# GNN layer kernel: query-row zeros issued by SyncE, sums stored one column later, count products in halves

**Profiler page.** How to read it: one execution, slowest core, us unless ns; L and a number is a source line. 1 busy time by engine, 2 the same in 40 slices (tenths; PEclk the granted TensorE clock), 3 DMA queues, 4 the chain that set the end, 5 groups by cost and what they waited for, 6 DMA issues and landing times. The chain is left out here.

```text
span 5743.9 us, 46208 instructions
## 1 busy us (share of the span) xinstructions
PE 3715.3 (65%) x13468; PEld 2446.7 (43%) x13468; DVE 4526.4 (79%) x7904; ACT 1444.1 (25%) x4020; POOL 3507.9 (61%) x3626
## 2 busy tenths in 40 slices
PE   2777777986666626999997444444444444444899
PEld 1655666873444415666665111112111111112666
DVE  8787888989366626888865899999999999997434
ACT  1333333333333323323321111111111111111422
POOL 3777777777777775433312777777777777775100
PEclk9855555555555557999998677777777777777999
DMA  3544444444433332211113888888888888886200
GB/s 87 159 152 153 149 150 159 145 151 150 150 108 101 111 114 63 68 62 63 60 42 120 260 284 277 287 280 279 287 278 280 284 278 284 282 278 199 66 20 26
DMA packets 328279, 968.57 MB, mean 169 GB/s; under 512 B 84476, under 2 KB 124101, under 8 KB 315994
## 3 DMA queue, kind: packets, MB, share of 16 engines
q0 software_dynamic: 198672, 578.35, 32.8%
q1 hardware_dynamic: 80970, 211.35, 10.4%
q10 hardware_dynamic: 48384, 175.92, 7.9%
HBM read 670.63 MB, written 294.73 MB: 168 GB/s over the span
## 5 line engine op out<-in xcount | busy, mean ns | idle before, releaser
L1803 POOL DMA_INDIRECT big<-keys_values,idx x1674 | 1587.4, 948 | 509.9 <-issue 508.4
L596 POOL DMA_INDIRECT big<-in_edge_attr,big x1568 | 1521.6, 970 | 610.1 <-issue 459.4
L2032 PE MATMUL bank<-big,ident 128*128 128x512 f32 x1674 | 949.0, 732 | 1159.7 <-DVE big L1883 1124.2
L909 PE MATMUL bank<-big,ident 128*128 128x128 f32 x2976 | 1124.9, 481 | 525.4 <-ACT bank L957 507.1
L2032 PEld LDWEIGHTS bank<-big,ident 128*128 128x128 f32 x1674 | 388.2, 239 | 1720.0 <-DVE big L1883 1228.7
L909 PEld LDWEIGHTS bank<-big,ident 128*128 128x128 f32 x2976 | 737.5, 307 | 835.1 <-ACT bank L957 719.6
L957 ACT ACTIVATE bank<-bank,big 128x128 f32<-128x128 f32 x1485 | 508.0, 342 | 1259.9 <-PE bank L909 1255.2
L1905 DVE TENSOR_TENSOR big<-big,bank 128x1536 f32<-128x1536 f32 x279 | 479.5, 1746 | 120.4 <-DMA big<-keys_values,idx 120.4
L648 DVE TENSOR_TENSOR big<-big,bank 128x1024 bf16<-128x1024 bf16 x400 | 484.4, 1211 | 97.6 <-PE bank L855 97.1
L1910 DVE TENSOR_REDUCE big<-big 128x48 f32<-128x1536 f32 x279 | 486.2, 1743 | 0.0
L1915 DVE TENSOR_TENSOR big<-big,bank 128x1536 f32<-128x1536 f32 x279 | 476.9, 1736 | 0.0
(11 more groups left out here) (357 smaller groups left out, 4571.8 us busy)
## 6 DMA issues: line engine op xcount, KB each, us to landing
running_sums<-big ACTq DMA_DIRECT2D x196, 512.0 KB, 2.9
running_attention<-big SPq DMA_DIRECT2D x46, 1632.0 KB, 7.5
queries_by_row<-big ACTq DMA_DIRECT2D x139, 512.0 KB
big<-queries_by_row SPq DMA_DIRECT2D x46, 1536.0 KB, 8.7
big<-keys_values,idx POOLq DMA_INDIRECT x1674, 3.8
big<-in_edge_attr,big POOLq DMA_INDIRECT x1568
keys_values<-big SPq DMA_DIRECT2D x5, 1792.0 KB, 6.8
big<-x_after_layer SPq DMA_DIRECT2D x7, 896.0 KB, 5.5
```

The costliest lines, as they stand in the source:

```text
L596: pool.indirect_dma_start(out=z.rows[:, r, k, :], out_offset=None, in_=w["edge_attr_128"][:, :], in_offset=bass.IndirectOffsetOnAxis(ap=z. ...
L909: pe.matmul(sum_of(k), lhsT=m.ident[:, :], rhs=z.rows[:, r, k, :], start=False, stop=True, skip_group_check=True).then_inc(s_sum, 1)
L1803: pool.indirect_dma_start(out=kv[:, r, k, :], out_offset=None, in_=t["kv"][:, :], in_offset=bass.IndirectOffsetOnAxis(ap=m.idx2[:, c:c + 1 ...
L2032: mm = pe.matmul(bank[pair % 4][:, :], lhsT=m.ident[:, :], rhs=kv[:, b % RINGK, i * S + j:(i + 1) * S + j + 1:S, D:KW], start=(j == 0), st ...
```

**Starting point.**

| what | value |
|---|---|
| median of 3 runs | 5744.88 us (5744.24 to 5754.06) |
| the profiled execution, its own time | 5745.57 us |
| its span | 5743.9 us |
| attribute stage: first and last gather (L596) start | 99.1 and 2141.0 us |
| first gather of the node stage (L1198) | 2166.9 us |
| PE, VectorE, ACT, POOL busy over the span | 65%, 79%, 25%, 61% |
| granted TensorE clock, mean of the span | 0.72 |

**Computes.**

```python
in_deg = jnp.minimum(jax.ops.segment_sum(ones, dst, num_segments=num_nodes), MAX_IN_DEGREE - 1)
out_deg = jnp.minimum(jax.ops.segment_sum(ones, src, num_segments=num_nodes), MAX_OUT_DEGREE - 1)
edge_proj = edge_attr @ W_sum + b_sum
sum3d = jax.ops.segment_sum(edge_proj, src, num_segments=num_nodes)
...
return x + z_in[in_deg] + z_out[out_deg] + cent_term + vor_term + sum3d
...
q = (h @ Wq + bq).reshape(n, HEADS, HEAD_DIM) * scaling
s = jnp.einsum('ehd,ehd->eh', q[row], k[col])
```

**Patch.** It has three parts.

1. The zeros of `queries_by_row` are issued by SyncE instead of ACT. SyncE waits for the same thing as before (both halves of batch b copied) before the b-th piece. Since its queue is in order, the 140 pieces stand at fixed places between its other duties: 20 ahead of the keys of the second part, 52 ahead of those of the third, 28 ahead of the tables, the last 40 behind them.
2. ACT issues the store of batch b-1 behind the carry of the second column of batch b, where it stood behind the copy in the first column.
3. `add_count` yields in the middle of its eight products. PE does the second four behind the next column, and begins no new piece of the shadow work before them in that column.

```diff
+CLEARED = (0, 20, 72, 100)
...
         load_node_inputs(sp, f, w)
+        qz = t["qrow"][0:ROWS, :].rearrange("(p k) d -> p (k d)", p=P)
+
+        def clear_queries(first, end):
+            for b in range(first, end):
+                sp.wait_ge(s_copied, 2 * b + 2)
+                part = slice(b * 1024, min((b + 1) * 1024, RP * D))
+                sp.dma_start(qz[:, part], z.zeros[:, 0:part.stop - part.start]).then_inc(s_zero, 16)
+
         for h in range(1, NP1):
+            clear_queries(*CLEARED[h - 1:h + 1])
             sp.wait_ge(s_lkey, h)
             store_keys(sp, t, later[h - 1], h, s_lkeys)
             sp.wait_ge(s_lkeys, 16 * (h + 1))
             load_places(sp, t, z, h, s_lt1)
+        clear_queries(CLEARED[NP1 - 1], CLEARED[NP1])
         sp.wait_ge(s_tab, 1)
...
+        clear_queries(CLEARED[NP1], ZEROS)
         sp.wait_ge(s_key, 1)
...
+        sp.wait_ge(s_zero, 16 * ZEROS)
...
             for j in range(GB):
                 part = sum(u * GB + j >= cut for cut in EDGE_CUT[1:NP1]) if k == 0 else 0
+                if j == GB // 2:
+                    yield HALF
                 mm = pe.matmul(bank[4 + k][:, part * 64:part * 64 + HI], lhsT=z.onehots[r].lo[:, :, j],
...
-                while placed < len(due) and due[placed] <= RATE * (c + 1) / GB:
-                    next(work)
+                if begun == HALF:
+                    begun = next(work)
+                while placed < len(due) and due[placed] <= RATE * (c + 1) / GB and begun != HALF:
+                    begun = next(work)
                     placed += 1
...
             act.dma_start(into[part][:, c:c + GB, :], z.rows[:, b % RING1]).then_inc(s_st[b % RING1], 16)
-            if b < ZEROS:
-                part = slice(b * 1024, min((b + 1) * 1024, RP * D))
-                act.dma_start(qz[:, part], z.zeros[:, 0:part.stop - part.start]).then_inc(s_zero, 16)
...
                 if k == 0 and b:
                     copy_half(b - 1, 1)
+                if k == 1 and b:
                     store(b - 1)
...
-        act.wait_ge(s_zero, 16 * ZEROS)
```

More of the change, by code:

```diff
@@ L64 @@
 READY = -1.0
+HALF = "half"
 RATE = 8.2
@@ L872, in shadow @@
                     for u in range(counted, counted + COUNTS_PER_TURN[h - 1]):
-                        add_count(u)
+                        yield from add_count(u)
                         yield
@@ L900, in shadow @@
                 yield
-        work, placed = shadow(), 0
+        work, placed, begun = shadow(), 0, None
         for b in range(B1 - DIRECT):
@@ L925, in scalar @@
         into = [t["sums"][P * at:P * (at + n), :].rearrange("(p k) f -> p k f", p=P) for at, n in zip(PART_START, PART_COLS)]
-        qz = t["qrow"][0:ROWS, :].rearrange("(p k) d -> p (k d)", p=P)
         act.wait_ge(s_sum, 2)
```

**After the run.** Change in run time: -0.85%.

| | before | after |
|---|---|---|
| median | 5747.12 us (4 runs, 5744.24 to 5754.06) | 5698.66 us (4 runs, 5696.37 to 5704.97) |
| profiled execution, its own time | 5745.57 us | 5699.72 us |
| span | 5743.9 us | 5698.0 us |
| last gather (L596, now L598) starts | 2141.04 us | 2093.8 us |

The ratio is 0.9915, 95% interval 0.9903 to 0.9926: 48 us less. Forecast was 5705, with a range of 5698 to 5722; the median lies at its lower edge. The mean granted clock of TensorE was 0.712 in the profiled execution, 0.723 before, so the gain isn't a faster clock. Two executions further down, one of the kernel before (9531 us) and one with the store six columns later (5885 us), had a lower granted clock than all others (0.37 and 0.66) and are left out.

What follows compares the result with a forecast made beforehand. POOL's gathers, held by waits for the store of the sums, bound the attribute stage: 43.5 us winnable less 3 us of remaining wait gives 40.5, so 5745.6 - 40.5 = 5705 us, range 5698 to 5722.

Steps and rivals of the forecast that it cites:

- The bound: Attribute stage: POOL's gathers, held by waits for the store of the sums; 43.5 us can be won.
- The zeros: Their issue on ACT delays a due carry by 0.45 us a batch; moving 140 issues to SyncE saves 63 us.
- The rival from the Trainium skill: DMA transfers, not their issue, are what counts, so nothing would be won: 5746; chance 0.04.
- The store behind the second carry: At a batch's store on ACT: moving it takes away 1.29 - 1.23 = 0.06 us a batch, 11 us in all.
- the chain: Attribute stage's columns, ACT's carry and PE's product taking turns: 1949 us, needing 1868 after the change, under POOL's 1897.
- The halves: Columns with four count products cost 1.23 us, as without counts: 7 us gained, or 7 lost at 1.29.
- The slack: Ring of four batches: columns may lag some 16 us behind POOL's gathers before POOL waits.
- VectorE's lead: Count units VectorE has ready ahead of PE, 960 to 1280 us: about 13 us, of which PE eats 12.
- The chain's lag: How far columns fall behind POOL's gathers: at worst some 10 us at the end of 960 to 1280 us.
- the limit of 16: Lag in us that the ring of four allows before POOL waits, with 2.8 us for a store to land.
- The size: POOL's last gather in the attribute stage starts 43.5 - 3 = 40.5 us sooner, and nothing changes behind it.
- The 3 us left for remaining waits: POOL's waits for the sums still left where two turns of the sorts follow closely; ends 0 and 10.

Runs made afterwards that it cites:

- three DMAs in gaps: Kernel before, with the store behind the second carry and the zeros as two half-size DMAs on ACT behind the fourth and seventh carries: 5697.8 us, ratio 0.9907.

**Why the prediction was right.**

**The bound.** POOL's gathers, held by the store of the sums, and after the change held by next to nothing: as forecast. The last gather starts 47.2 us sooner, and 45.9 of the span follow.

**The zeros.** 0.45 us a batch, read from batches with and without them, was the term that counts, and its experiment alone gives the whole gain. The rival from the Trainium skill, "DMA: Bandwidth & Descriptors", section "Issuing engines are not separate DMA queues", is half right here. The transfers do touch each other across issuers (2.8, 3.8, 4.8 us for a store to land), and 0.45 us of issue is small beside that; but it stood on the path, and so it was the part that counted.

**The store behind the second carry.** I counted 0.06 us a batch, 11 us of the chain, and that carries would stand at most 1.25 us apart at a store. That step is wrong: they are still 1.29 us apart in the changed kernel, with no issue ahead of them. Over all batches the median of this gap is 1.29 us both with the store ahead (zeros on SyncE alone) and with none ahead (the change without the halves). So the 0.06 was never the store's; what makes it stays open. A copy alone doesn't: behind the copy in the middle of a batch the carries stand 1.23 us apart. It cost the forecast nothing, because the chain is under POOL anyway. Nor did I see that this part alone could do the work of the first.

**The halves.** Four count products cost a column nothing, as taken. Their 7 us are hidden under POOL here; alone they gave 4 to 5 us at the edge of the noise, with no shorter wait in the trace, so their worth where POOL waits isn't shown.

**The slack.** VectorE's lead was to shrink by 12 of 13 us: PE reached the last unit 1.0 us after VectorE had made it (12.7 before). The chain's lag peaks at 13 us at 1252 us; "some 10" had been said. And the limit of 16 had 2.8 us in it for a store to land, which is now 3.8 in the median and up to 5.6, so the limit is about 15, and at worst about 14. The margin was thus nearly used up: POOL's one wait, 1.1 us, stands at 1272 us. That the slack was just enough is in part luck. A delayed store and delayed keys, which add 7 and 6 us, make POOL wait.

**The size.** 40.5 us were forecast for the last gather, 47.2 came. The 3 us left for remaining waits were 0.8; the gathers' own time fell by 3.8 us (1521.6 to 1517.8), which I had let only into the range. The rest is in starts of the stage 0.4 us apart and in issue time. Against the medians the gain is 48 to 52 us, since the profiled run of the kernel before was among its faster ones (5745.6 of 5744 to 5757). Two slips of the working change nothing: 63 of the 81 us that leave the chain are nearly four fifths, not two thirds, and 140 issues on SyncE hold its queue 140 x 0.32 = 45 us, not 63.

**Not tried:** later places for the third part's keys. From about batch 82 on PE's columns wait for counts that VectorE makes only when the keys are back, and SyncE would wait for those columns: each for the other. That is argued from the code alone.

**What to carry to other kernels.**

An issue of a DMA costs what it holds up, not what it takes: look for what is due behind it on its engine, and move it behind that before you move it to another engine. When two engines take turns, compare the turn with and without the suspect in the same trace; batches that lack it are an experiment already made. And ask how far a ring lets a slow stretch be repaid later: here some 15 us of slack hid the 0.06 us left in each batch, the dearer columns among counts and a store that lands 1 us later. Once the chain was under POOL's pace, what more was taken off it gained nothing.

**What the runs showed of the hardware.**

- DMA issues on ACT get longer when they follow each other: 0.33, 0.45 and 0.81 us back to back, 0.33 each when a carry or more lies between (same sizes, run with three DMAs in gaps). On SyncE an issue of the zeros has a median of 0.32 us, and a second one right behind it 0.43 (zeros written twice).
- An issue can run beside the engine's own instruction: a store's issue starts at 1361.64 us with the carry of the same time.
- A gather that starts while VectorE's min or max of the sort runs ends 0.82 us after that instruction, so it takes from 0.94 to 1.98 us by how much of it is left (rows of the wide and narrow steps). Of three widths of the steps the middle one was best: POOL busy 1571.7, 1517.8 and 1596.3 us with pieces of 512, 1024 and 2048 columns.
